# Mixture of experts behind a modulated layer: token rows stored in order and gathered by a list, in place of rows scattered to their slots

### What is the reference?

```python
ys  = cond * (1 / sqrt(256))
d   = rsqrt((ys * ys) @ (weight * weight) + 1e-8)
hid = ((x * ys[:, None, :]) @ weight) * d[:, None, :]        # 128 batches x 64 tokens
logits = hid @ wr.T                                          # (T, E)
vals, idx = top_k(logits, 2)
gating = softmax(logits where chosen, -inf elsewhere)
mask = chosen by token and expert
pos  = cumsum(mask, axis=0) - 1                              # place in the expert's queue
keep = mask & (pos < cap)
dispatch[e, pos] = token where keep, T elsewhere             # token by slot
xg = hid_pad[dispatch]
h  = gelu(einsum('ecd,edf->ecf', xg, w1) + b1)
y  = einsum('ecf,efd->ecd', h, w2) + b2
out = x + segment_sum(y * gating[dispatch, e], dispatch)
```

### Which lines change?

Rows are stored by plain DMAs of SyncE in token order (`hidden`). For every group VectorE and GpSimd build one-hot matrices of each slot's lane and column, the latter times the token's number, and TensorE multiplies them into `list_bank`, which after 16 groups holds the token of every slot; slots without a token get the number of a row of zeros. GpSimd gathers each block's rows by three indirect DMAs by that list, two blocks ahead. ScalarE scales x in place of VectorE, the ring of modulation banks has three in place of four, the early blocks and the filling of empty slots are gone, and all 16 copies of x to the output are issued behind the last stored set.

```diff
+    hidden = nc.dram_tensor("hidden", [T + PAD, ROW], F32, kind="Internal").ap()
...
+            def store_rows(s):
+                sp.wait_ge(rows_ready, s + 1)
+                sp.dma_start(hidden[s * TS * P:(s + 1) * TS * P, :].rearrange("(j p) c -> p j c", p=P),
+                             rows[s % ROW_RING][:, :, :]).then_inc(rows_stored[s % ROW_RING], 16)
...
+            for s in range(GROUPS // 2 - 4, SETS):
+                store_rows(s)
             sp.wait_ge(w_lo_done, PIECES)
             load_weights(1)
...
+            for g in range(GROUPS):
+                copy_x(g)
...
         def _(pool):
+            pool.wait_ge(const_in, 16 * CONSTS)
             for s in range(SETS):
-                pool.wait_ge(list_ready, s + 1)
-                for j in range(TS):
...
-                        pool.indirect_dma_start(
-                            slot_rows, bass.IndirectOffsetOnAxis(slots[s % ROW_RING][:, c, j:j + 1], axis=0),
...
+                pool.wait_ge(slots_ready, s + 1)
+                for h in range(PAIR):
+                    g = s * PAIR + h
+                    if g >= HOT_RING:
+                        pool.wait_ge(listed, g - HOT_RING + 1)
                     for c in range(TOP_K):
+                        for j in range(TILES):
+                            t = h * TILES + j
+                            at = s * TS + t
+                            ins = pool.tensor_scalar(col_hot[g % HOT_RING][:, c, j, :], lane_sb[:, :],
+                                                     col_of[s % 2][:, c, t:t + 1], ids_sb[:, at:at + 1],
+                                                     ALU.is_equal, ALU.mult)
+                    ins.then_inc(cols_ready, 1)
...
+            def gather():
+                for s in range(SUBS):
+                    pool.indirect_dma_start(
+                        xg[:, s, :], None, hidden,
+                        bass.IndirectOffsetOnAxis(gather_ids[:, s:s + 1], axis=0),
+                    ).then_inc(gathered, 16)
...
+            def next_block(k, tile):
+                pool.wait_ge(t_done, k)
+                pool.sem_inc(pool_paced)
+                pool.wait_ge(meta_done, k)
+                pool.sem_inc(pool_paced)
+                list_block(k, tile)
+                pool.wait_ge(gather_listed, k + 1)
+                pool.sem_inc(pool_paced)
+                gather()
...
+            pool.wait_ge(ids_ready, 1)
+            list_block(0, 0)
+            pool.wait_ge(pad_zero, 16 * SUBS)
+            for i in range(ROW_RING):
+                pool.wait_ge(rows_stored[i], 16 * (SETS // ROW_RING))
+            pool.wait_ge(gather_listed, 1)
+            gather()
+            next_block(1, SUBS)
+            pool.wait_ge(out_written, out_filled)
             pool.wait_ge(plan_ready, 1)
+            _, end = plan_of(pool, 0)
+            with pool.Fori(0, end - LAG) as b:
+                next_block(b + LAG, (b + LAG) * SUBS)
+                adds(b)
...
+            def list_slots(g):
+                pe.wait_ge(lanes_ready, g + 1)
+                pe.wait_ge(cols_ready, g + 1)
+                for c in range(TOP_K):
+                    for j in range(TILES):
+                        mm = pe.matmul(list_bank[:, 0:COLS], lane_hot[g % HOT_RING][:, c, j, :],
+                                       col_hot[g % HOT_RING][:, c, j, :], start=(g == 0 and c == 0 and j == 0),
+                                       stop=(g == GROUPS - 1 and c == TOP_K - 1 and j == TILES - 1))
+                mm.then_inc(listed, 1)
...
                 turn_back(g - 1)
+                if g >= 4:
+                    list_slots(g - 4)
             turn_back(GROUPS - 1)
+            list_slots(GROUPS - 4)
+            positions(SETS - 1)
+            for g in range(GROUPS - 3, GROUPS):
+                list_slots(g)
...
+            def scale_x(g):
+                tile = x_in[g % X_RING]
+                act.wait_ge(x_loaded[g % X_RING], 16 * (g // X_RING + 1))
+                for k in range(KC):
+                    for i in range(GB):
+                        b = g * GB + i
+                        ins = act.mul(tile[:, k, i * S:(i + 1) * S], tile[:, k, i * S:(i + 1) * S], ys_t[:, k, b:b + 1])
+                ins.then_inc(xs_ready, 1)
...
             for g in range(GROUPS):
+                if g + 2 < GROUPS:
+                    scale_x(g + 2)
                 copy_back(g)
...
+            def list_lanes(g, found):
...
+                dve.tensor_tensor(lane_hot[g % HOT_RING], lane_sb[:, 0:P].unsqueeze(1).unsqueeze(1).to_broadcast(HOT),
+                                  lane_of[g // PAIR % 2][:, :, at:at + TILES].unsqueeze(3).to_broadcast(HOT),
+                                  ALU.is_equal).then_inc(lanes_ready, 1)
...
+            choose(SETS - 1)
+            set_gates(SETS - 1)
+            list_lanes(GROUPS - 3, found)
+            found = find_slots(SETS - 1, None)
+            for g in range(GROUPS - 2, GROUPS):
+                list_lanes(g, found)
...
+            dve.wait_ge(listed, GROUPS)
+            whole(dve.tensor_tensor, ids[:, :], list_bank[:, 0:COLS], base_ids[:, :, :].rearrange("p e t -> p (e t)"),
+                  ALU.add).then_inc(ids_ready, 1)
```

More of the change, by code:

```diff
@@ L33 @@
 X_RING = 4
-ROW_RING = 5
-SET_ROWS = 16 * TOP_K * TS
+ROW_RING = 4
+HOT_RING = 3
+M_RING = 3
 GATE_AT = P
 UPPER_AT = P + E
-ID_AT = 2 * P + E
-ROW = 272
+ROW = 2 * P + E
 SUBS = 3
@@ L46 @@
 BLOCKS = -(-CAP // SLOTS)
[L47 to L51, removed]
+LEAST = 4
+TILES_E = BLOCKS * SUBS
+COLS = E * TILES_E
+MID = T // 2
+LAG = 2
+MAGIC = float(3 << 22)
 RING = 4
@@ L54 @@
 OPEN = 2
-assert ROWS == 512 and T % (4 * ROWS) == 0 and BLOCKS < 16 and LEAST * SLOTS <= CAP
+assert ROWS == 512 and T % (4 * ROWS) == 0 and BLOCKS < 16 and LEAST * SLOTS <= CAP and COLS <= 256
 WCOLS = KC * F
@@ L62, with build @@
 BIG = 3.0e38
[L63 to L68, removed]
+assert COLS * P < NO_SLOT and MID <= 1 << 12
+def build(nc, x, x_t, cond_t, w, wr_t, w1, b1_t, w2, b2, ident, tri, expert_low, slot_base, middle_ids, lanes,
+          plan_consts, slot_consts, out):
+    hidden = nc.dram_tensor("hidden", [T + PAD, ROW], F32, kind="Internal").ap()
     x_cols = x_t.rearrange("(k p) (g n) -> g p k n", p=P, n=ROWS)
@@ L92, in build @@
         base_sb = sb("slot_base", [P, E])
-        ids_sb = sb("ids", [P, T // P], I32)
+        ids_sb = sb("middle_ids", [P, T // P])
+        lane_sb = sb("lanes", [P, COLS])
         w_sb = sb("w", [P, KC, D])
@@ L107, in build @@
         before_e = sb("before_e", [P, E + 1])
[L108 to L111, removed]
+        plan = sb("plan", [P, 2 * (E + 1)], I32)
+        plan_f = sb("plan_f", [P, E + 1])
         filled_e = sb("filled_e", [P, E])
-        full_e = sb("full_e", [P, E])
-        part_e = sb("part_e", [P, E + 1])
-        holes = sb("holes", [P, E + 1], I32)
+        valid = sb("valid", [P, E, TILES_E])
+        base_ids = sb("base_ids", [P, E, TILES_E])
+        ids = sb("ids", [P, COLS], I32)
         ys_t = sb("ys_t", [P, KC, B])
@@ L143, in build @@
         weighed = sb("weighed", [P, 2, TS, E])
-        slots = [sb(f"slots{i}", [P, 2, TS], I32) for i in range(ROW_RING)]
+        slot_of = sb("slot_of", [P, 2, TS])
+        near = sb("near", [P, 2, TS])
+        col_of = [sb(f"col_of{u}", [P, 2, TS]) for u in range(2)]
+        lane_of = [sb(f"lane_of{u}", [P, 2, TS]) for u in range(2)]
         w_raw = sb("w_raw", [P, 2 * WCOLS])
@@ L149, in build @@
         xg = sb("xg", [P, SUBS, ROW])
-        gates = sb("gates", [P, SUBS, E])
-        ids_now = sb("ids_now", [P, SUBS], I32)
+        gates = sb("gates", [P, 2 * SUBS * E])
+        gather_ids = sb("gather_ids", [P, SUBS], I32)
+        add_ids = sb("add_ids", [P, SUBS], I32)
+        ids_ring = sb("ids_ring", [P, 4 * SUBS], I32)
         XT = KC * SLOTS
@@ L157, in build @@
         h_lo = [sb(f"h_lo{i}", [P, SLOTS], F32R) for i in range(RING)]
[L159 to L163, removed]
+        y = [sb(f"y{s}", [P, D]) for s in range(SUBS)]
+        PAIRS = TOP_K * TILES
+        lane_hot = [w_hi[1][:, i * PAIRS * P:(i + 1) * PAIRS * P].rearrange("p (c j n) -> p c j n", c=TOP_K, j=TILES)
+                    for i in range(HOT_RING)]
+        col_hot = [w_lo[1][:, i * PAIRS * COLS:(i + 1) * PAIRS * COLS].rearrange("p (c j n) -> p c j n", c=TOP_K, j=TILES)
+                   for i in range(HOT_RING)]
         cond_in = sem("cond_in")
@@ L189, in build @@
         pos_done = sem("pos_done")
-        list_ready = sem("list_ready")
-        placed = [sem(f"placed{u}") for u in range(2)]
-        need_ready = sem("need_ready")
+        rows_ready = sem("rows_ready")
+        rows_stored = [sem(f"rows_stored{i}") for i in range(ROW_RING)]
+        slots_ready = sem("slots_ready")
+        lanes_ready = sem("lanes_ready")
+        cols_ready = sem("cols_ready")
+        listed = sem("listed")
+        ids_ready = sem("ids_ready")
         totals_read = sem("totals_read")
@@ L199, in build @@
```

(175 more changed lines are left out.)

157 lines of the change are left out of this document (49 added, 108 removed).

### What does the profiler show before the change?

The page is one execution under the profiler, slowest core; times in us unless marked ns, Lnnn a source line. Parts: engine busy times, 40 slices in busy tenths (PEclk is TensorE's granted clock), DMA queues, the critical chain, the costliest instruction groups (busy, mean ns, idle before and its releaser), DMA issues.

```text
span 973.0 us, 18506 instructions
## 1 busy us (share of the span) xinstructions
PE 908.2 (93%) x6284; PEld 870.1 (89%) x6285; DVE 477.3 (49%) x1264; ACT 484.1 (50%) x978; POOL 353.1 (36%) x270
## 2 busy tenths in 40 slices
PE   4999683879999999999999999999999999999995
PEld 2566583779999999999999999999999999999995
DVE  5798543233554445444544464455444644444442
ACT  0332243334665556555655565556555655555552
POOL 0277777774431322312313223132231322313213
PEclk9999787899999999999999999999999999999998
DMA  7688382756331431342313423432143221312222
GB/s 252 213 276 288 127 282 103 228 169 146 51 67 33 137 51 34 63 123 45 56 33 78 108 35 65 120 61 39 33 104 82 56 44 33 67 34 54 46 33 33
DMA packets 66234, 94.94 MB, mean 98 GB/s; under 512 B 7328, under 2 KB 55584, under 8 KB 65824
## 3 DMA queue, kind: packets, MB, share of 16 engines
q1 hardware_dynamic: 38496, 58.32, 19.8%
q0 software_dynamic: 26016, 35.93, 19.8%
q10 hardware_dynamic: 1696, 0.38, 0.2%
HBM read 54.54 MB, written 48.46 MB: 106 GB/s over the span
## 4 chain that ended last, share of the span: by engine, by line
PE 78%; POOL 12%; issue 6%; DMA 2%; DVE 1%; POOLq 0%; ACT 0%; SPq 0%; DVEq 0%
PE bank L484 12%; PE bank L485 12%; PE bank L486 12%; PE bank L474 12%; PE bank L473 12%; PE bank L472 12%; POOL slot_rows L363 12%; PE bank L462 3%; PE bank L405 1%; DMA slot_rows<-sb_rows,sb_slots 1%; DMA sb_ys_t<-in_cond_t 0%; DMA sb_xg<-slot_rows 0%; POOL out_rows L375 0%; POOLq L363 0%; PE bank L417 0%
## 5 line engine op out<-in xcount | busy, mean ns | idle before, releaser
L375 POOL DMA_INDIRECT out_rows<-sb_y,sb_add_later x126 | 201.7, 1601 | 519.0 <-DVE sb_y L915 461.7
L882 DVE TENSOR_TENSOR sb_h_lo<-sb_h_raw,sb_h_hi 128x384 fp32r<-128x384 f32 x368 | 204.8, 557 | 300.3 <-ACT sb_h_hi L612 296.0
L612 ACT ACTIVATE sb_h_raw<-bank,sb_b_now 128x384 f32<-128x384 f32 x368 | 215.1, 584 | 274.3 <-PE bank L474 272.6
L484 PE MATMUL bank<-sb_w_hi,sb_h_hi 128*128 128x256 f32 x1104 | 313.9, 284 | 0.0
L485 PE MATMUL bank<-sb_w_lo,sb_h_hi 128*128 128x256 f32 x1104 | 310.8, 282 | 0.0
L486 PE MATMUL bank<-sb_w_hi,sb_h_lo 128*128 128x256 f32 x1104 | 310.7, 281 | 0.0
L472 PE MATMUL bank<-sb_xt_hi,sb_w_hi 128*128 128x384 f32 x736 | 249.5, 339 | 0.2 <-issue 0.2
L474 PE MATMUL bank<-sb_xt_hi,sb_w_lo 128*128 128x384 f32 x736 | 249.5, 339 | 0.0
L473 PE MATMUL bank<-sb_xt_lo,sb_w_hi 128*128 128x384 f32 x736 | 249.4, 339 | 0.0
L612 ACT ACTIVATE sb_h_hi<-bank,sb_b_now 128x384 fp32r<-128x384 f32 x368 | 212.3, 577 | 0.0
L486 PEld LDWEIGHTS bank<-sb_w_hi,sb_h_lo 128*128 128x128 f32 x1104 | 211.5, 192 | 0.0
(11 more groups left out here) (114 smaller groups left out, 498.0 us busy)
## 6 DMA issues: line engine op xcount, KB each, us to landing
sb_xg<-slot_rows SPq DMA_DIRECT2D x46, 408.0 KB
sb_w_raw<-in_w SPq DMA_DIRECT2D x16, 1024.0 KB, 10.2
sb_x<-in_x_t SPq DMA_DIRECT2D x16, 512.0 KB, 4.5
out_rows<-in_x SPq DMA_DIRECT2D x16, 512.0 KB
slot_rows<-sb_empty SPq DMA_DIRECT2D x9, 408.0 KB, 4.4
slot_rows<-sb_rows,sb_slots POOLq DMA_INDIRECT x128
out_rows<-sb_y,sb_add_later POOLq DMA_INDIRECT x126, 4.0
sb_b<-in_b SPq DMA_DIRECT2D x1, 1024.0 KB, 7.6
```

The costliest lines, as they stand in the source:

```text
L375: pool.indirect_dma_start(out, bass.IndirectOffsetOnAxis(ids[:, s:s + 1], axis=0), y[s], None, compute_op=ALU.add,).then_inc(added, 16)
L484: pe.matmul(y, hi, w_hi[u][:, cols], start=(f == 0), stop=False)
L612: ins = act.activation(h[f % RING][:, :], h_bank[f % H_BANKS][:, 0:SLOTS], ACT.Gelu_apprx_tanh, bias=b1_now[u][:, f:f + 1])
L882: dve.tensor_tensor(h_lo[f % RING][:, :], h_raw[f % RING][:, :], h_hi[f % RING][:, :].bitcast(F32), ALU.subtract).then_inc(h_ready, 1)
```

### How fast was the old version?

| | before |
|---|---|
| median of 3 runs | 974.78 us (974.39 to 976.87) |
| the profiled execution's own time | 974.83 us |
| its span | 973.0 us |
| mean granted TensorE clock | 0.972 |
| TensorE busy | 908.2 us (93%) |
| VectorE busy | 477.3 us (49%) |
| ScalarE busy | 484.1 us (50%) |
| GpSimd busy | 353.1 us (36%) |
| DMA | 94.94 MB, mean 98 GB/s |

### What was expected?

Nearly full VectorE was to bound routing and TensorE the block stage: last turn back at 127 us, then a serial chain to block 0 at 152 us, plus 826 us of blocks, span 978 us, time 980 us, range 962 to 1002 us.

### Faster or slower?

Change in run time: +8.7%.

The changed kernel takes 1060.26 us (median of 8 runs, 1059.7 to 1061.18) beside 975.9 us of the kernel before: the ratio is 1.0866, 95% interval 1.0854 to 1.0878, some 84 us slower. The profiled execution spans 1059.9 us at a mean granted clock of 0.946.

The account below looks back on a forecast made before the run.

Parts of the forecast that it names:

- Routing is set by the fullest engine, VectorE, and the last turn back comes at 127 us: Routing stage: VectorE, nearly full at 22.8 of 24 us, sets the pace; last turn back at 127 us against 114 us.
- Behind the last turn back the chain is 25 us: Before block 0, serially: choosing to lanes 11 us; one-hots, list matmuls and sum 8 us; three gathers 6 us with issue.
- The block stage takes 826 us from its first transposes: Block stage: 819 us without stalls plus an estimated 7 us of pipeline filling; nothing moves behind 218 us, where TensorE is full.
- The 7 us in it for filling the pipeline: Start of the block stage: an estimated 7 us to fill the pipeline at a low clock, added to 819 us.
- The head start goes: Block 0 began at 114 us among the stores; now its gather waits for the whole list, starting at 152 us.
- the stall that the change removes: First expert's later blocks waiting for GpSimd's indirect stores: TensorE idle 32 of 104 us, from 114 to 218 us.
- break-even: First block's start at which the span equals the 973 us of before: put at 147 us, with block 0 forecast at 152 us.
- a term of 8 us: Behind the last turn back: the last one-hots on GpSimd, list matmuls and sum of ids, together 8 us.
- ScalarE's scalings, near 3.8 us a group, fit under the group time: Routing stage: ScalarE gains 16 scalings a group, each 0.21 to 0.38 us, near 3.8 us, just under the group time.

### Why was the prediction right in its direction and wrong in its size?

**The main cause.** The change put 128 one-hot operations of GpSimd, about 1 us each, on the path to the first block: in the chain of work that ended last they take 80 us. Part of that is their rate and part their place. TensorE takes its work in order, and it was to multiply one group's one-hots into the list before it modulated the group on which the next set's slots depend; so the first half of a set's one-hots, their list matmuls, the modulation and the next set's slots ran one after the other, 24.1 us a set against 11.2 us before. And the last four groups' 32 one-hots, 33 us, came behind everything else. With the list matmuls moved one group later, and nothing else, the kernel took 1018.8 us in place of 1060.3 us; with one-hots over an eighth of the columns (a list for the first expert alone) 1036.1 us; with both 1004.8 us.

The forecast had the first block at 152 us and a span of 978 us. It began at 227 us in a span of 1059.9 us: 75 us of the difference lie ahead of the first block, 7 us behind it.

**Routing is set by the fullest engine, VectorE, and the last turn back comes at 127 us.** This step failed. It came at 183 us with VectorE half idle. I compared the engines' work per group and so took the pipeline's depth for granted; the path through the queues, from GpSimd to TensorE and back to GpSimd, set the pace. With the list matmuls one group later, the one-hots over an eighth of the columns and the copies of x issued in the routing stage, the last turn back came at 130 us. Even there VectorE was busy for 76% and TensorE for 85% of 41 to 130 us, so that VectorE sets the pace is not shown. TensorE's waits for one-hots, 70 us in all, came with a lower clock: 0.79 was granted from 41 to 182 us, between its two levels of 1.2 and 2.4 GHz, against 1.00 from 20 to 41 us, and the eight modulation matmuls of a round took 5.6 us against 3.4 us in that earlier stretch.

**Behind the last turn back the chain is 25 us, 8 us of it for the last one-hots, the list matmuls and the sum.** This term was too small. Measured: 44 us from the last turn back to the first block's transposes, 33 us of it GpSimd's backlog of one-hots. I gave the last one-hots with the matmuls and the sum 8 us, though no row had priced an elementwise operation of GpSimd. In the kernel with the three edits just named the same way took 28 us. The Trainium skill, in GPSIMD Engine Reference, section "Performance versus the Vector engine", states 1.03 cycles an element for a loop body bound by its read and write ports and about 1.8 as the best case of a tight unrolled loop, at 1.2 GHz. An estimate from these figures of that page is 0.14 to 0.25 us for 168 columns; the traces show 0.92 us for 168 columns and 0.45 us for 21, so the measurement decides.

**The block stage takes 826 us from its first transposes, and the change moves nothing in it.** The sum was near, the second half was not right. The 7 us in it for filling the pipeline had no row behind them: the kernel before, once its first block was held, took 821 us, 2 us more than the 819 us without them. With the list the stage took 833 us. Most of that difference is 0.23 us in each of 46 blocks, and it comes from where the buffers lie in SBUF: with unused tiles that put them back at their old addresses the block took 17.47 us again in place of 17.70, the stage 823 us and the whole kernel 1051.5 us, 8.7 us less. The last 2 us stay open.

**The head start goes.** Right, and it is larger than the stall that the change removes. The kernel before, held until all rows are stored, took 1037.6 us, 62.5 us more: its first block began 102 us later, and the stage behind it was only 38 us shorter (821 us in place of 859). So to break even the first block has to begin by about 152 us (the span of 973 us less 821 us), or by 140 us with the 833 us that the stage takes with the list; it began at 227 us.

That the direction came out right was partly luck. The forecast put the first block a mere 5 us behind break-even, and 55 of the 84 us lost went away with the later list matmuls and the narrow one-hots, costs that it had only inside a term of 8 us. Its own reason, the lost head start, does hold: with those two edits and the early copies the first block began at 158 us, and the kernel was still 17 us slower than the one before.

**ScalarE's scalings, near 3.8 us a group, fit under the group time.** Their size was right: 62.7 us busy for 16 groups, 3.9 us a group (one lasts 0.34 us, but successive ones overlap). They did not set the pace: ScalarE still waited 79 us for TensorE's rows, and the kernels above gained their time with the scalings in place.

**The copies of x.** In the changed kernel itself the first gather took 4.9 us to land. With the list matmuls later and the one-hots narrow it came earlier, among the copies, and took 13.0 us; with the copies issued in the routing stage on top of these two edits it landed in 2.65 us and the kernel took 992.1 us.

What is left at 992.1 us against 975 us is 17 us, in a kernel that lists the first expert's tokens alone. By the addresses some 9 to 12 us of it should go, which is an estimate from the runs above: the three edits and the addresses were not tried together, nor were the one-hots made on another engine.

### What carries over to other kernels?

When a new stage of work joins a pipeline, walk one item around the engines' queues in their order, and look for a ring in which an engine waits, in order, for a result that needs its own next item; comparing the engines' busy times does not show it, and moving one wait a step later can be worth more than making the work cheaper. Price an operation on an engine from a row of that engine, and give it a wide range where there is none. Before removing a stall, ask what was done early because of the arrangement that stalls: hold that work back in the old kernel and time it.

### What did the runs show of the hardware that was not expected?

A GpSimd `tensor_scalar` with two per-partition operands took 446 ns over 21 columns and 919 ns over 168 (medians), which works out, from these two widths alone, at 3.2 ns a column over some 380 ns.

The addresses of operands in SBUF changed the pace of otherwise identical matmuls: a block of 126 took 17.70 us at the changed kernel's addresses and 17.47 us at those of before, at a granted clock of 1.00 in both. Which of the buffers matters, and why, stays open. A shift of all of them together by 672 bytes, as in the kernel with one-hots over 21 columns, changed nothing: the block stage still took 833 us there.

SyncE's bulk copies, issued at once, slowed the first block's three indirect gathers to 13.0 us from issue to landing, with the DMA engines 99% busy; with the copies issued earlier they took 2.65 us, at a DMA share of 0.15.
